# Positions loaded from GpSimd's queue, and VectorE's order in attention group 0

## The diff under test

The load of the positions moves from the sync queue, where it stood between `pack_a` and `w_qkv`, to GpSimd's queue, behind GpSimd's four fills of constants. On VectorE, `join`, `turn_tile` and `spread_k_tile` of tile 1 come ahead of `take_max` of tile 0 instead of behind it. No instruction of computation is added or removed.

```diff
         def _(sp):
             sp.dma_start(pa[:, :], pack_a).then_inc(in_pa, 16)
-            sp.dma_start(pos_sb[:, :], pos).then_inc(in_pos, 16)
             sp.dma_start(wqkv[:, :, :], w_qkv).then_inc(in_wqkv, 16)
             sp.wait_ge(in_pa, 16)
...
             for stage in (turn_b, turn_a, join, turn_tile, spread_k_tile):
                 stage(0, 0)
-            turn_a(0, 1)
+            for stage in (turn_a, join, turn_tile, spread_k_tile):
+                stage(0, 1)
             take_max(0, 0, 1)
-            for stage in (join, turn_tile, spread_k_tile):
-                stage(0, 1)
             take_below(0, 0, 1)
             take_max(0, 1, 1)
             take_below(0, 1, 1)
...
             pool.memset(x2[:, :, HIDDEN:HIDDEN + 1], (HIDDEN * EPS) ** 0.5)
             pool.memset(one[:, :], 1.0).then_inc(const_ready, 1)
+            pool.dma_start(pos_sb[:, :], pos).then_inc(in_pos, 16)
             pool.wait_ge(const_ready, 1)
```

## The computation

```python
def ada_rms(x, t, w, tw):
    n = x * jax.lax.rsqrt(jnp.mean(jnp.square(x), axis=-1, keepdims=True) + EPS)
    return n * (w * (1.0 + t @ tw.T))[:, None, :]

h = ada_rms(x, time_emb, ln1_w, ln1_tw)
q, k, v = h @ Wq.T, h @ Wk.T, h @ Wv.T              # split into heads of 32
q, k = apply_rope(q, pos_ids), apply_rope(k, pos_ids)   # cos and sin of pos * inv_freq
attn = softmax(einsum('bkgsd,bktd->bkgst', q, k) / sqrt(32))
x = x + (attn @ v) @ Wo.T
h = ada_rms(x, time_emb, ln2_w, ln2_tw)
return x + (silu(h @ Wg.T) * (h @ Wu.T)) @ Wd.T
```

## Where the time went without the edit

| what | value |
|---|---|
| median of 3 runs | 110.58 us (110.37 to 111.3) |
| the profiled execution's own time | 108.88 us |
| its span | 107.1 us |
| granted TensorE clock, mean | 1.00 |
| TensorE busy over the span | 102.3 us (96%) |
| VectorE busy | 72.7 us (68%) |
| ScalarE busy | 53.1 us (50%) |
| GpSimd busy | 51.8 us (48%) |
| first matmul of the MLP starts | 23.28 us |

### Its profile

How to read it: one execution, slowest core, us unless ns; L and a number is a source line. 1 busy time by engine, 2 the same in 40 slices (tenths; PEclk the granted TensorE clock), 3 DMA queues, 4 the chain that set the end, 5 groups by cost and what they waited for, 6 DMA issues and landing times.

```text
span 107.1 us, 2359 instructions
## 1 busy us (share of the span) xinstructions
PE 102.3 (96%) x761; PEld 95.4 (89%) x761; DVE 72.7 (68%) x175; ACT 53.1 (50%) x141; POOL 51.8 (48%) x73
## 2 busy tenths in 40 slices
PE   5999789999999999999999999999999999999990
PEld 3876578769999999999999999999999999999990
DVE  1379779895876993698999837899954446556311
ACT  3155859997886246225762452346425524444300
POOL 1027494999999885205257351052523400555500
PEclk9999999999999999999999999999999999999999
DMA  2979999700000000000020000000200000200011
GB/s 61 280 196 317 422 418 421 294 18 0 0 3 0 6 0 0 0 0 6 0 101 0 0 0 9 0 0 0 98 6 0 0 0 0 101 6 0 0 49 49
DMA packets 3419, 7.66 MB, mean 72 GB/s; under 512 B 592, under 2 KB 1616, under 8 KB 3408
## 3 DMA queue, kind: packets, MB, share of 16 engines
q1 hardware_dynamic: 3120, 7.25, 18.4%
q10 hardware_dynamic: 288, 0.27, 1.1%
HBM read 6.47 MB, written 1.05 MB: 70 GB/s over the span
## 4 chain that ended last, share of the span: by engine, by line
PE 88%; DVE 7%; issue 2%; ACT 1%; DVEq 0%
PE ps_gu L412 43%; PE ps_a L375 4%; PE ps_a L283 4%; PE ps_a L285 4%; PE ps_d L283 4%; PE ps_d L284 4%; PE ps_a L284 4%; PE ps_d L285 4%; PE ps_s L385 3%; PE ps_d L292 3%; PE ps_t L385 2%; PE ps_s L342 2%; PE ps_t L301 2%; PE ps_s L348 2%; PE ps_t L394 1%
## 5 line engine op out<-in xcount | busy, mean ns | idle before, releaser
L1066 POOL TENSOR_TENSOR hf_l<-hf,hf_h 128x256 fp32r<-128x256 f32 x32 | 25.2, 790 | 38.7 <-ACT hf_h L951 38.7
L412 PE MATMUL ps_gu<-h_h,wgu_h 128*128 128x256 f32 x128 | 27.1, 293 | 0.0
L412 PE MATMUL ps_gu<-h_l,wgu_h 128*128 128x256 f32 x128 | 25.6, 282 | 0.0
L412 PE MATMUL ps_gu<-h_h,wgu_l 128*128 128x256 f32 x128 | 25.6, 281 | 0.0
L944 ACT ACTIVATE th<-ps_gu 128x256 f32<-128x256 f32 x32 | 12.2, 382 | 22.0 <-PE ps_gu L412 21.7
L412 PEld LDWEIGHTS ps_gu<-h_h,wgu_h 128*128 128x128 f32 x128 | 20.0, 189 | 0.8 <-ACT h_h L922 0.6
L728 DVE SCALAR_TENSOR_TENSOR sg<-th,ps_gu 128x256 f32<-128x256 f32 x32 | 13.3, 416 | 10.8 <-ACT th L944 10.6
L412 PEld LDWEIGHTS ps_gu<-h_h,wgu_l 128*128 128x128 f32 x128 | 19.7, 188 | 0.0
L412 PEld LDWEIGHTS ps_gu<-h_l,wgu_h 128*128 128x128 f32 x128 | 19.6, 188 | 0.0
L951 ACT ACTIVATE hf_h<-hf 128x256 fp32r<-128x256 f32 x32 | 13.2, 412 | 9.5 <-DVE hf L737 9.5
L737 DVE TENSOR_TENSOR hf<-sg,ps_gu 128x256 f32<-128x256 f32 x32 | 13.4, 419 | 0.9
(11 more groups left out here) (151 smaller groups left out, 184.5 us busy)
## 6 DMA issues: line engine op xcount, KB each, us to landing
wgu<-in_w_gu SPq DMA_DIRECT2D x4, 512.0 KB, 9.4
xk<-in_x_tok SPq DMA_DIRECT2D x2, 512.0 KB, 10.2
wd<-in_w_d SPq DMA_DIRECT2D x2, 512.0 KB, 10.8
out_x<-xk SPq DMA_DIRECT2D x3, 256.0 KB, 2.2
pb<-in_pack_b SPq DMA_DIRECT2D x1, 576.0 KB, 7.3
xt<-in_xT SPq DMA_DIRECT2D x1, 512.0 KB, 8.1
wqkv<-in_w_qkv SPq DMA_DIRECT2D x1, 320.0 KB, 4.8
pa<-in_pack_a SPq DMA_DIRECT2D x1, 288.0 KB, 3.0
```

Of the source, the lines that this page charges most:

```text
L412: mm = pe.matmul(ps_gu[:, n % RING, part, :], w[:, m, span(part * KH + k, 1, P)], h[:, k, :], start=(step == 0 and k == 0), stop=(step == ...
L1066: pool.tensor_tensor(hf_l[:, m], hf[:, m], hf_h[:, m].bitcast(F32), ALU.subtract).then_inc(hf_lo, 1)
```

## Measured

Slower: a run takes 1.2% more time than it did.

| what | before | after |
|---|---|---|
| median of 20 runs, us | 109.56 (108.77 to 111.3) | 110.54 (110.11 to 113.37) |
| profiled execution's own time, us | 108.88 | 110.36 |
| its span, us | 107.1 | 108.6 |
| first matmul of the MLP starts at, us | 23.28 | 24.63 |

The changed kernel is slower: ratio 1.0115, 95% interval 1.0088 to 1.0142.

A forecast was written before the change was run, and what follows sets the result against it. It took the chain of group 0's attention across VectorE, TensorE and ScalarE to set the time where the change acts. From 110.58 it subtracted 0.5 for VectorE's order, nothing for the loads: 110.1 us, range 109.4 to 111.0.

The forecast's parts named there:

- The new order starts tile 1's join: VectorE: tile 1's join, held by GpSimd's sine product until 11.08, starts 0.54 earlier; TensorE's scores some 0.5 earlier; gain about 0.5 us.
- Up to 0.58 us of lateness in the positions costs nothing: VectorE's idle 0.41 behind the angles and 0.17 before tile 0's rotation absorb a later landing than about 4.1.
- The load is issued at about 1.0 instead of 1.16: Positions' load: issued at about 1.0 instead of 1.16, but from another kind of queue.
- I take the landing to stay within that: Positions' load from GpSimd's queue: lands no more than 0.58 us later than about 4.1, so lateness costs nothing.
- The worst case: Load from GpSimd's queue lands about 1.5 us later, 0.9 beyond slack; time about 111.0; slower by over 1% 0.12.
- What the chain of group 0's attention loses arrives at the end nearly whole: Group 0's attention: the MLP behind it keeps TensorE full, so the chain's gain or loss reaches the end nearly whole.
- the sum: Whole kernel: 110.58 us before, minus 0.5 for VectorE's order, nothing for the loads, gives 110.1.

## Afterwards

### Why the prediction was wrong

The prediction was 110.1 us, 0.5 below the kernel before, with the range 109.4 to 111.0 and a chance of 0.12 for slower by over 1%. The kernel came out slower, 110.54 us against 109.56, ratio 1.0115 with the interval 1.0088 to 1.0142.

**The main cause is the positions' load, which landed 1.9 us later than before.** VectorE could start on the positions at 6.02 us instead of 4.11, and the angles, the modulation and tile 0's rotation, which stand behind one another on that engine, slid with them. With the load moved to GpSimd's queue and VectorE's order left as it was, the kernel took 111.29 us against 109.2 (ratio 1.0208); with the new order alone it took 108.67 (0.9971, interval 0.9931 to 1.001).

- *The new order starts tile 1's join, which completes the rotation of its queries and keys, at about 11.1 us, 0.54 earlier, and gains about 0.5 us.* Right in mechanism, and about right in size. In the profile with the new order alone, the time from tile 0's rotation to tile 1's keys shrank by 0.46 us, though the time of that kernel does not clear its noise and its join began at 11.65, since the rotation was late. In the changed kernel tile 0's rotation started 2.02 us late and tile 1's scores 1.35, so there the order gave back 0.67: all of VectorE's work is late, and GpSimd's product (11.85 + 0.94 = 12.79) no longer holds the join at 12.97. That gain is clear in the times too: with the load moved, the ratio is 1.0208 (1.016 to 1.0257) in the old order and 1.0115 (1.0088 to 1.0142) in the new one.
- *Up to 0.58 us of lateness in the positions costs nothing, since VectorE is idle for 0.41 us behind the angles and 0.17 before tile 0's rotation.* The slack was read rightly, and used up more than three times. VectorE's first angle instruction ran at 6.02 instead of 4.11, and its modulation, which stands behind the angles in VectorE's program, at 7.20 instead of 5.67: 1.53 late, so the idle time of 0.41 had absorbed 0.38.
- *The load is issued at about 1.0 instead of 1.16.* It was issued at 1.35, 0.19 later than before and not 0.16 earlier: 0.32 us passed between the last of GpSimd's fills and the issue.
- *"I take the landing to stay within that."* This is the step that failed. It put the lateness of the load at no more than 0.58 us and its cost at nothing, and gave no reason; it came out at 1.91 us, and the load alone cost 2.1 us. In effect it carried the old duration (2.9 us from issue to landing, second in the sync queue, ahead of w_qkv) over to another place. With nothing else in flight the load from GpSimd's queue landed 1.9 us after its issue; with pack_a (288 KB) and x (256 KB) beside it, 3.7; in the changed kernel, behind 320 KB of w_qkv too, 4.7. Put back on the sync queue but behind w_qkv, it reached VectorE at 6.13 us, as late as from GpSimd's queue, and the kernel took 110.68 us against 109.11 (ratio 1.0144). So GpSimd's queue is not slow in itself, and a place behind the large load is enough for the loss. That this place is the whole cause on GpSimd's queue is not shown: with w_qkv held back the positions were still 0.93 us later than in the kernel before, of which 0.18 is the later issue; the rest may be the queue's or that of the other load handed over before it. By the Trainium skill (DMA: Bandwidth & Descriptors, Issuing engines are not separate DMA queues), DMAs started by different engines run on the same 16 DMA engines and interleave. That they share them fits the runs, in which the load took longer the more the other queues were given; interleaving did not save the small load, since no packet of it moved in the changed kernel between 2.1 and 4.3 us, while 475 packets of the other two queues did.
- *The worst case: the load lands about 1.5 us later, 0.9 beyond the slack.* It had the right mechanism, put at a lateness too small by 0.4, and the prediction gave a slowdown of over 1% a chance of only 0.12. One term was missing from it. Late VectorE work meets GpSimd's modulation of group 1, which takes from 8.03 to 9.08 us: VectorE's `sin_in`, an angle instruction, took 0.97 instead of 0.23 us. With GpSimd's instruction held back it took 0.23 again, and the kernel 109.97 us against 109.2 (ratio 1.0081, interval 1.0057 to 1.0105, which overlaps that of the changed kernel). So tile 0's rotation was late by 1.91 - 0.38 (idle time ahead of the modulation) + 0.74 (collision) - 0.25 (wait ahead of the rotation, and gaps) = 2.02.
- *What the chain of group 0's attention loses arrives at the end nearly whole.* Right: 1.35 us at the first matmul of the MLP, 1.5 in the span.
- *The absolute time.* The 110.58 us that the sum started from were three runs; twenty gave 109.56. That the measured 110.54 lies within the range is luck: a start too high by 1.0 us hid most of the error. From 109.56 the same sum gives 109.1, and the measured time is 1.5 above it.

The traces give +2.1 us for the load and -0.5 to -0.7 for the order, some 1.5 together; the medians give 2.1, -0.5 and 1.0, and the ratio of 1.0115 is 1.3 us of 109.56. What lies between is within the intervals.

### What to carry to other kernels

A small load that a chain waits for belongs ahead of the large ones. On one queue, 0.49 us of later issue behind a load of 320 KB made 2.02 us of later arrival. A queue of its own did not protect the small load here: it waited longer the more bytes the DMA engines had been given on the others. The time from issue to landing in a profile is that of a place among the other loads, and may not be carried over to another place. When work on VectorE slides later, see which GpSimd instruction it will then run beside: here the slide grew by 0.74 us.

### What the runs showed of the hardware

The 4 KB load from GpSimd's queue took 1.9 us from issue to landing with the DMA engines otherwise empty, with its first packets in the stretch from 2.7 to 2.9 us. Among the weights the first packets came between 4.3 and 4.5 us, though GpSimd was done with its part at 2.07 in both. Why a queue of its own did not help is open.

GpSimd's `hx` (1.05 us, inputs in SBUF) stopped VectorE's `tensor_scalar` from SBUF to SBUF, which then took 0.97 instead of 0.23 us, and, where the order of events differed, VectorE's `tensor_tensor` with both inputs in SBUF, which took 1.22 instead of 0.42. In both GpSimd had started first (8.03 against 8.19, 8.45 against 8.55), and both ended within 0.3 us of GpSimd's end (9.16 against 9.08, 9.77 against 9.49), while GpSimd's instruction kept its 1.05 us. In the kernel before, the same GpSimd instruction ran from 7.94 to 8.98 beside VectorE's sine product of tile 0, which has one of its inputs in PSUM (the memory that TensorE writes its results to); that product took 0.64 us, as it did in the changed kernel with no `hx` beside it. The Trainium skill (SBUF — State Buffer, Who interferes with whom) has VectorE and GpSimd share a pair of ports under an exclusive lock, which a `tensor_scalar` can take in its fast mode and a `tensor_tensor` with two SBUF inputs takes against GpSimd's reads, and the one that comes first blocks the other. The traces agree with it in both instructions.

The first stage also varies by itself. The same five filler matmuls, which TensorE runs ahead of the statistics of tile 0, took 0.71 us in the profile of the kernel before and 1.27 in that of the new order alone, with a granted clock of 1.00 shown for both, and this hid a gain of 0.46 us in that trace. In the other four timed kernels they took 0.71, 0.76, 1.18 and 1.27. The twelve fillers at the start took 2.74 us in every one, 0.23 each; 1.27 is 0.25 each and 0.71 is 0.14. What decides between the two paces is not shown.
